# First attention: a step's value products are split by queries, half inside the next step and half at its end

### What is the reference?

```python
x = x + _layernorm(_L0_attn_ref(_layernorm(x), w_q, w_k, w_v, w_o))
# _L0_attn_ref
scores = jnp.einsum('bhqd,bhkd->bhqk', q, k) / jnp.sqrt(jnp.float32(D_K))
attn = jax.nn.softmax(scores, axis=-1)
out = jnp.einsum('bhqk,bhkd->bhqd', attn, v)
return jnp.einsum('bse,oe->bso', out, w_o)
# then: gated feed-forward part, causal attention with ALiBi (one key and value head), adapter part
```

### Which lines change?

In the first attention the value products of a step are issued in two parts of 256 queries: the first in the next step ahead of its third key product (or ahead of the row part just before it, if that is the first of its unit), the second at the end of that step, where all of them were. A turn's first step keeps one part, so seven of eight steps are split, and the last step of all keeps one. The semaphore `pv_done` rises with the second part. The projection pieces that run in the middle of some late steps move to the same place, behind the first part. The second, causal attention keeps its value products whole.

```diff
-            def values(i):
+            def values(i, a, b):
...
-                pe.wait_ge(st_used, max(exps_of[i]) + 1)
+                if a == first:
+                    pe.wait_ge(st_used, max(exps_of[i]) + 1)
                 for h in range(GH):
-                    ins = pe.matmul(o_ps[32 * h:32 * h + 32, first:HALF], vone[:, it % 2, kt, h % vh, :],
-                                    probs[:, (i % ring) * GH + h, first:HALF], start=kt == 0, stop=i + 1 == first_of[t + 1])
-                ins.then_inc(pv_done, 1)
+                    ins = pe.matmul(o_ps[32 * h:32 * h + 32, a:b], vone[:, it % 2, kt, h % vh, :],
+                                    probs[:, (i % ring) * GH + h, a:b], start=kt == 0, stop=b == HALF and i + 1 == first_of[t + 1])
+                if b == HALF:
+                    ins.then_inc(pv_done, 1)
+
+            def value_parts(i):
+                it, half, kt, first, _ = steps[i]
+                if first or i == first_of[2 * it + half] or causal:
+                    return [(first, HALF)]
+                return [(0, HALF // 2), (HALF // 2, HALF)]
...
-                keys, tile = 0, tile if 0 <= tile < tiles_ahead else None
-                for kind, *which in step_order(i):
+                tile = tile if 0 <= tile < tiles_ahead else None
+                order = step_order(i)
+                middle = next(n for n, item in enumerate(order) if item[0] == "key" and sum(
+                    o[0] == "key" for o in order[:n]) == 2)
+                if middle and order[middle - 1][0] == "row" and order[middle - 1][2] == 0:
+                    middle -= 1
+                parts = value_parts(i - 1) if i else []
+                for n, (kind, *which) in enumerate(order):
+                    if n == middle:
+                        if len(parts) == 2:
+                            values(i - 1, *parts.pop(0))
+                        if tile is not None:
+                            out.tile_piece(pe, tile, 2 * odd, s_ps)
                     if kind == "row":
                         row_scores(*which)
                     elif kind == "key":
                         key_scores(i, *which)
-                        keys += 1
-                        if keys == 2 and tile is not None:
-                            out.tile_piece(pe, tile, 2 * odd, s_ps)
...
-                if i:
-                    values(i - 1)
+                for part in parts:
+                    values(i - 1, *part)
...
-            values(len(steps) - 1)
+            values(len(steps) - 1, steps[-1][3], HALF)
```

### What did one profiled run look like?

How to read it: one execution, slowest core, us unless ns; L and a number is a source line. 1 busy time by engine, 2 the same in 40 slices (tenths; PEclk the granted TensorE clock), 3 DMA queues, 4 the chain that set the end, 5 groups by cost and what they waited for, 6 DMA issues and landing times. The chain is left out here.

```text
span 2096.1 us, 31854 instructions
## 1 busy us (share of the span) xinstructions
PE 1923.5 (92%) x11664; PEld 1088.5 (52%) x11664; DVE 1403.7 (67%) x2438; ACT 1162.4 (55%) x2422; POOL 242.1 (12%) x305
## 2 busy tenths in 40 slices
PE   6999999999999999879999998499999999999684
PEld 4865333333333333458888887364444444444463
DVE  5346999999999998444334232467777877773567
ACT  3224888888788888544222221224777777774453
POOL 0000000110000000341011010100002000003413
PEclk9999999999999999989999999697999999999898
DMA  6582544355434530323010000472544443322101
GB/s 206 158 191 75 78 77 93 63 83 82 78 62 82 77 74 22 96 87 97 1 40 21 21 21 0 146 176 64 97 100 83 99 94 77 77 62 72 47 21 60
DMA packets 118636, 165.60 MB, mean 79 GB/s; under 512 B 48372, under 2 KB 52852, under 8 KB 118336
## 3 DMA queue, kind: packets, MB, share of 16 engines
q1 hardware_dynamic: 112256, 142.28, 31.1%
q0 software_dynamic: 6224, 21.29, 3.2%
HBM read 104.92 MB, written 58.06 MB: 78 GB/s over the span
## 5 line engine op out<-in xcount | busy, mean ns | idle before, releaser
L959 DVE TENSOR_REDUCE maxesB<-banksB 128x1 f32<-128x1024 f32 x512 | 601.9, 1215 | 85.6 <-PE banksB L1028 85.4
L909 ACT ACTIVATE probsB<-banksB 128x512 f32<-128x512 f32 x1024 | 529.5, 603 | 127.6 <-PE banksB L1039 127.4
L956 DVE CUSTOM_DVE_ANT_0 junkG<-banksG,rampG 128x896 bf16<-128x896 f32 (+7 forms) x512 | 368.2, 756 | 106.5 <-PE banksG L1028 99.4
L1039 PE MATMUL banksB<-q_stackB,k_stackB 50*128 50x512 f32 x1024 | 403.6, 471 | 4.1 <-ACT probsB L909 2.1
L909 ACT ACTIVATE probsG<-banksG 128x512 f32<-128x512 f32 (+3 forms) x768 | 326.1, 492 | 120.2 <-PE banksG L1050 66.6
L1028 PE MATMUL banksB<-k_stackB,q_stackB 48*128 48x512 f32 x1024 | 344.1, 441 | 3.9
L1039 PEld LDWEIGHTS banksB<-q_stackB,k_stackB 50*128 50x128 f32 x1024 | 166.6, 184 | 264.6 <-ACT probsB L909 232.6
L1039 PE MATMUL banksG<-q_stackG,k_stackG 54*128 54x512 f32 (+3 forms) x768 | 262.8, 419 | 20.9 <-ACT probsG L909 16.0
L1072 PE MATMUL banksB<-probsB,v_onesB 128*32 128x512 f32 x2048 | 273.5, 606 | 0.0
L1028 PE MATMUL banksG<-k_stackG,q_stackG 52*128 52x512 f32 (+3 forms) x768 | 251.4, 415 | 8.0 <-DVE maxesG L956 7.9
L1028 PEld LDWEIGHTS banksB<-k_stackB,q_stackB 48*128 48x128 f32 x1024 | 153.7, 185 | 85.8 <-DVE maxesB L959 75.1
(11 more groups left out here) (301 smaller groups left out, 2808.7 us busy)
## 6 DMA issues: line engine op xcount, KB each, us to landing
q_stackB<-q_parts SPq DMA_DIRECT2D x96, 128.0 KB
k_stackB<-k_parts SPq DMA_DIRECT2D x96, 128.0 KB
q_stackG<-q_parts SPq DMA_DIRECT2D x96, 128.0 KB
q_parts<-partsA SPq DMA_DIRECT2D x16, 512.0 KB, 4.0
k_parts<-partsA SPq DMA_DIRECT2D x16, 512.0 KB, 2.8
turns<-o_copyB SPq DMA_DIRECT2D x32, 256.0 KB, 2.2
q_parts<-partsF SPq DMA_DIRECT2D x16, 512.0 KB, 2.8
turns<-o_copyG SPq DMA_DIRECT2D x32, 256.0 KB, 3.1
```

The costliest lines, as they stand in the source:

```text
L909: act.activation(probs[:, (i % ring) * GH + h, first:HALF], st_ps[:, n % n_st, first:HALF], ACT.Exp).then_inc(st_used, 1)
L956: dve.tensor_tensor_reduce(junk[:, n % JUNK, 0:width], scores, ramp[:, SEQ - width:SEQ], 1.0, LOWEST, ALU.add, ALU.max, out).then_inc(maxe ...
L959: dve.reduce_max(out, scores, AX.X).then_inc(maxed, 1)
L1039: ins = pe.matmul(st_ps[:, n % n_st, first:HALF], kst[at, it % 3, h % kh, kt * P:(kt + 1) * P], qst[at, it % 3, half, h % GS, first:HALF], ...
```

### How fast was the old version?

| | us |
|---|---|
| median of 3 runs | 2093.04 (2090.45 to 2093.83) |
| profiled execution, time | 2097.88 |
| its span | 2096.1 |
| TensorE busy | 1923.5 (92%) |
| VectorE busy | 1403.7 (67%) |
| ScalarE busy | 1162.4 (55%) |
| row maxima, first attention (VectorE, L959, x512) | 601.9, 1215 ns each |
| exponentials, first attention (ScalarE, L909, x1024) | 529.5, 603 ns each |
| key products, first attention (L1039, x1024) | 403.6 |
| row products, first attention (L1028, x1024) | 344.1 |
| value products, first attention (L1072, x2048 records) | 273.5, 606 ns each |

### What was predicted before the run?

It took a 2.61 us step loop through ScalarE's exponential as the bound; split, 2.46 us, gaining 0.14 a step, 1.0 a turn, 29 us over some 29 turns, less perhaps 1: 2065 us, 8 in 10 between 2049 and 2088.

### Did it help?

New time over old: 0.989, so faster.

The kernel after took 2069.68 us (median of 4 runs, 2064.19 to 2080.46), against 2093.43 us for the kernel before (4 runs, 2090.45 to 2098.12): a ratio of 0.989, 95% interval 0.9862 to 0.9918. That is 24 us less, where 28 us less had been predicted. The profiled spans are 2069.7 and 2096.1 us.

A forecast was written before the change was run, and what follows sets the result against it.

The forecast's parts named there:

- 0.14 us gained in a split step: First attention, seven of a turn's eight steps: a split step takes 2.46 us instead of 2.61, gaining about 0.14.
- 1.0 us a turn: First attention: gain of a turn, with seven of its eight steps split at about 0.14 us each.
- 29 us over the turns: First attention: 1.0 us gained in each of some 29 of the 32 turns, those that have row work.
- 1 us lost at the end: Last, quiet steps, with projection pieces right behind each value part: a loss of perhaps 1 us.
- The sum of the new step: Split step: two pairs of score products 0.33 + 0.33, half the values 0.57, the same again: 2.46 us.
- The feared case: Value halves of 256 columns overlap badly: 0.75 instead of 0.57 us, step 2.8, time 2137 us; slower overall given 0.12.
- about 0.1 us in each direction for a switch: Half-array to full-array switches and back: load 0.50 against 0.40, about 0.1 drain and load towards values; second pair added.

### Why was the prediction right?

Predicted were 2065 us, from 0.14 us gained in a split step, 1.0 us a turn, 29 us over the turns and 1 us lost at the end; measured were 2069.68 us against 2093.43 for the kernel before. The mechanism and each of these terms came in; the 4 us that are missing were not foreseen.

**The main cause.** In the kernel before, a step of the first attention was a loop of latencies and not TensorE's work, though TensorE showed 99% busy: value products 0.99 us, first key product until its exponential starts 0.53, that exponential 0.52, then the fourth key product, which needs its bank (three banks for four key products), 0.13 until its weights load and 0.44 more until the next value products; 2.61 us in all. The change puts half of the value products between the second and third key product, so the run of four key products is cut into two runs of two, and the exponential runs under work that TensorE has to do anyhow. The split step was measured at 2.47 us, and the thirty turns together got 29.3 us shorter, 1 us each.

**That ScalarE's exponential closed the loop: shown.** With exponentials over half the queries alone, and TensorE's work unchanged, the kernel before fell from 2092.83 to 2079.67 us and its turn from 21.06 to 20.05. With the row maxima over half the keys alone, VectorE's work in a turn fell from 19.36 to 11.13 us and the kernel stayed at 2093.96 (ratio 1.0001, 0.9986 to 1.0017). So VectorE, the busier of the two, held nothing that can be measured in the kernel before, in spite of the waits for it that the profile lists.

**That the split across the step is what cuts the loop: shown.** The value products whole in the middle of the step made the kernel slower, 2117.71 us, since four key products still come in one run and the step became 2.68. Both halves together at the end gave 2089.93 us, no difference that can be measured, and a turn of 21.06 us. Of the orders tried, only the one with a half ahead of the third key product and a half at the end gains. That the bank is the reason why the fourth key product waits is read from its weight load's wait for ScalarE; the number of banks was not varied.

**The sum of the new step: right to 0.01.** I had put 0.33 + 0.33 + 0.57, twice, 2.46 us. The trace shows 0.34 + 0.32 + 0.58 and 0.33 + 0.33 + 0.57. The feared case, halves of the value products at 0.75 us because four column groups of 256 columns overlap badly, did not come: to the start of the next product, four value products of 256 columns take 0.57, eight in a row 1.00, and four of 512 columns 0.99.

**What holds the step after the change.** With exponentials and maxima both cut, the split step stayed at 2.47 us, so it is TensorE's own sequence and not VectorE, though VectorE works 195 of 200 us there. That sequence includes the second pair of switches between products on half of the rows and value products on all rows. Relieved in the same way, the kernel before had turns of 19.31 us and the kernel after of 19.85. So with short exponentials the split makes an undisturbed turn 0.5 us longer, though the whole times, 2055.27 and 2057.67 us, do not tell the two apart. And 0.5 us is not the whole price: the relieved kernel before still had a wait for ScalarE in each step of 2.39 us. An estimate of its step without that wait, from starts in its trace, is 0.99 for the values, 0.34, 0.24 and 0.23 between the four rounds of score products and 0.33 to the next values, 2.13 us, against 2.47 for the split step: about 0.34 us of TensorE's time a step, which the change pays to be rid of 0.48 us of waiting (2.61 less 2.13). The 0.14 between them is what a split step gained.

**Where the prediction was off: 28 us against 24.** The 29 us of the turns (measured 29.3) and the 1 us lost in the last, quiet steps (measured 1.05) came in, though over thirty turns and not the 29 that had been counted. Not foreseen were 4.0 us lost in the first turn of the profiled run. In both profiles TensorE idled for part of the 10 us around the start of the first step (8.57 and 8.59 us busy from 180 to 190 us). Then, in the kernel after, the granted clock was 0.50 of full speed, the lower of its levels (1.2 GHz), from 195 to 200 us; in the profile of before it was back at 0.90 by then:

```profile
195.00:200.00 5.00, 5.00 (x32) 1.41 (x24) 3.13 (x3) 2.73 (x6) 0.00 (x0) 0.50 0.00 0
200.00:205.00 5.00, 5.00 (x32) 1.71 (x28) 2.93 (x3) 2.19 (x5) 0.00 (x0) 0.56 0.00 0
```

In the kernel after the products were already longer at 190.57 us (0.63 instead of 0.50), before its first half value product at 194.79, so the split did not bring the clock down; it can only have kept it down. From 188 to 210 us, the first steps, the mean clock was 0.69 in the kernel after and 0.54 in it with both cuts, and 0.84 to 1.00 in the six kernels that have a step's value products in one group. Two profiles against six suggest that the split order keeps the low clock longer there, but that is not shown: each kernel has one profile, and no run tested it. The two profiled executions differ by 26.4 us and the medians by 24; the rest is within the spread of the runs of the kernel after, 2064.19 to 2080.46.

**What a switch costs.** The prediction took about 0.1 us in each direction for a switch between products on half of the rows and value products on all of them. By starts: where the next weights are loaded ahead and nothing switches, score products follow each other every 0.23 to 0.24 us; the value products come 0.33 after the last score products, and the first score products after values last 0.49 instead of 0.39, with 0.33 to 0.34 to the next. The Trainium skill, TensorEngine Tiling (Array Packing), section Key Properties, says that changing the tiling mode drains TensorE. The trace agrees in that each direction shows about 0.1 us, and the split doubles the number. It does not show a drain apart from a weight load that was not made ahead: in the kernel before, a key product behind other score products, with no switch, also lasts 0.50 where its weights were loaded only as it began.

```profile
603.95 0.39 PE L1039 MATMUL banksB<-q_stackB,k_stackB 50*128 50x512 f32 x1
...
604.23 0.18 PEld L1039 LDWEIGHTS banksB<-q_stackB,k_stackB 50*128 50x128 f32 x1
604.23 0.50 PE L1039 MATMUL banksB<-q_stackB,k_stackB 50*128 50x512 f32 x1
```

### What carries over to other kernels?

An engine that is busy 99% may still be in a latency loop, above all where products in different parts of the array overlap: add up one period from starts, and compare it with the same products where nothing holds them. When N products feed another engine through fewer than N banks, look for the product that reuses the first bank, and put independent work ahead of it. Here it had to be cut, and not moved whole, since moving only turned the loop round (2117.71 us). Price the cut too: by the estimate above it paid because the 0.48 us of waiting that it removed from a step are more than the 0.34 us that the second group of value products costs. To learn which of two busy engines closes a loop, shorten each one's work alone with the other engines' work unchanged: busy shares and wait lists pointed at both here. And compare periods inside the stage, since the rest of the kernel, with the same code, took 1207.8 to 1224.7 us from one profile to another.

### What did the runs show of the hardware that was not expected?

Eight value products of 256 columns over four column groups (sixteen records) take 1.07 us in one group, as long as four of 512 columns (eight records, 1.06): twice the number of products cost nothing at this size.

The two kernels of the whole-value order with shortened exponentials had single turns of up to 25 us against a usual 19.31 or 20.05. They begin with TensorE waiting for the small DMAs that write the rows of the maxima, and the granted clock is low behind the wait: in the kernel with both cuts, in the turn of 24.12 us from 540.58, TensorE was idle for 2.70 us, and the clock was 0.64 from 545 to 550 us and 0.68 from 550 to 555. The turn is 4.8 us longer than the usual one, nearly twice the wait. What delays these transfers in some turns and not in others is open. Fast steps alone don't do it: the split kernel with both cuts, at 19.85 us a turn, waited for them only 2.6 us in five waits of TensorE, the longest 0.8.
